# A language-model tower: stack rows sent ahead, feed-forward low parts moved forward, and the token attention's high parts given to ScalarE

## The chip, the cores and the metric

The kernel runs on one core of a Trainium2 chip. A core has five engines with queues of their own: TensorE (PE, matrix products into PSUM, of eight banks), VectorE (DVE), ScalarE (ACT), GpSimd (POOL), and SyncE (SP), which here only issues DMAs. Each executes its own instructions in program order and waits on semaphores for the others. The metric is the device time of one execution of the whole program in microseconds, and less is better.

## The reference

For four sequences of 512 token ids the tower computes a token attention without softmax, a 16-head attention with softmax, and a feed-forward block with a low-rank part made of the sequence's own tokens.

```python
e = jax.nn.one_hot(idx, Vn)                       # [B, 512, 256]
layer_one = jnp.einsum('ts,bsv->btv', pos_embd, e)
attention = jnp.einsum('btv,bsv->bts', e @ Wq.T, layer_one @ Wk.T)
h = jnp.einsum('bts,bsv->btv', jnp.where(causal, attention, 0.0), e @ Wv.T) + 0.001
...
q, k, v = ...                                     # of layernorm(h): 16 heads of 16
attn = softmax(jnp.einsum('bnhd,bmhd->bhnm', q, k) / 4)
h = h + (attn @ v) @ out_w.T + out_b
...
x = layernorm(h)
f = x @ W1.T + scale * jnp.einsum('bsd,bhd->bsh', x, m1) + b1
f = gelu(f)                                       # exact gelu, 1024 wide
h = h + f @ W2.T + scale * jnp.einsum('bsh,boh->bso', f, m2) + b2
```

`m1` and `m2` are products of tokens 1 to 16 of the normalised rows.

## The kernel before, in words

Every value that enters a wide product is held as two parts, a rounded high part (`_h`) and what is missing (`_l`), and the product is three passes: high by high, low by high, high by low. So each tile that leaves PSUM is taken twice: one engine writes the high part (a copy, mostly on ScalarE), then VectorE subtracts it from the bank and writes the low part.

The program is a prologue, which prepares weights and the front of sequence 0, and then one loop over three sequences and a fourth, last pass. Work of the next sequence is folded into the present one. A pass for sequence b holds, on TensorE:

- The attention in 16 steps s (4 groups of 4 heads, 4 key blocks), each with four transposed score products (`scoresT_block`, L1073), exponentials on ScalarE into `probs` (L492), and a product with the values (`weigh_values`, L1086). Beside them run the score products that only serve the row maxima (`scores_for_max`, L1008), each reduced by VectorE (`max_of`, L677). Sixteen maxima make a group; the group's negated maxima are turned (`turn_max`), split into `neg_max_h` and `neg_max_l`, and sent by DMA into two rows of `q_stack` (`stack_max`, L294). `k_stack` and `q_stack` have three slots, filled by DMAs from `qk_h` and `qk_l` (`k_rows` L264, `q_rows` L269), three for the keys and three for the queries of a group.
- In steps 10 to 13 also the token attention of sequence b + 1 (`att_product`, `tok_product`, L887). Product k goes to bank 3 or 4; products 2 and 3 wait until the low part of product 0 or 1 has been taken out of the same bank. VectorE's `att_split` masks (L608), casts the high part (L611) and subtracts the low part (L613). The results are in `hot`.
- The output projection, the queries, keys and values of b + 1, and the normalisation of `h`: residual (L766), statistics (L769, L626, L628) on VectorE, the power on GpSimd (L358), two row tiles normalised by VectorE (L638), two by ScalarE (L516), which needs `shift` (L774).
- The feed-forward in eight chunks k. `up(k)` (L1239, L1243) makes a chunk, ScalarE applies gelu (L535) and writes the high part (L529), VectorE the low part (`hidden_low`, L831), and `down(k)` (L1248) adds it into four output banks. AHEAD is 4: while `down(k)` runs, `up(k + 4)` follows. Into this TensorE also weaves the first 20 score products of sequence b + 1, three a chunk and later two, and VectorE their maxima. The first twelve all use bank 5, so each waits for the maximum before it; the later ones have two banks.
- The tail: the low-rank correction, the queries of b + 2, and the last folded scores, up to 24 (LEAD).

The order on every engine is the order of the Python code; nothing is planned by a scheduler. In the prologue and in the last pass `keep_busy` (L1021) issues products into a spare bank whose results nobody reads. `first_stacks` on SyncE sends the stack rows of groups 0 and 1; after it come the four output DMAs, and the next pass of the loop begins with `stack_max(0)` and the rows of group 2.

## Time and profile before

| | |
|---|---|
| median of 3 runs | 532.1 us (531.76 to 532.19) |
| profiled execution | 530.49 us, of it 528.8 us span |
| TensorE busy, clock granted | 482.2 us (91%), mean 0.98 of full speed |
| VectorE, ScalarE, GpSimd busy | 336.8, 274.8, 60.8 us |
| first row maximum / first transposed score | 48.74 us / 68.41 us |
| the same point of one loop pass to the next | 120.0 us |

The span goes from the first to the last instruction. TensorE's busy share is that of pipelined matmuls, whose modelled ends overlap: a stretch of 100% may still contain waits of some tenths of a microsecond. They are seen in the start times: a product with 512 columns follows another after 0.23 us at full clock. The granted clock is 0.5 in slices 5 and 6 of 40, and full nearly everywhere else.

### The profile page before, as it was taken

To read this page: it belongs to the slowest core of one execution; us is meant where nothing else is said; L and a number is where in the kernel's file an instruction comes from. 1 tells how busy PE (TensorE), PEld (TensorE's weight loads), DVE (VectorE), ACT (ScalarE), POOL (GpSimd) and SP (SyncE) were. 2 spreads that over 40 slices of the span, in tenths; PEclk is the share of its full clock that TensorE was granted. 3 is DMA by queue.
4 is the path that set the end of the run, shared out by engine and by line. 5 is a ranking of instruction groups with operands and counts; after the bars stand their busy time and mean duration, and the time that the engine had idled before them with its cause. 6 is when DMAs were issued, how large, how long until landed. Compare 5 with 4: busy or idle time off the path is not lost.

```text
span 528.8 us, 8224 instructions
## 1 busy us (share of the span) xinstructions
PE 482.2 (91%) x2672; PEld 330.9 (63%) x2672; DVE 336.8 (64%) x710; ACT 274.8 (52%) x485; POOL 60.8 (11%) x84
## 2 busy tenths in 40 slices
PE   4989699999999989999999989999999999998895
PEld 2877455575777755576777755566777765535594
DVE  3764867754766867854856868754856777713524
ACT  6823246665353366665353366655453366684451
POOL 4037000000200320000200320001200320000200
PEclk9999759999999999999999999999999999999998
DMA  8409124000530054000440054000450054000001
GB/s 221 169 1 120 28 32 63 3 1 22 79 42 2 0 100 61 1 1 20 69 50 0 0 100 61 1 1 20 60 59 0 1 101 62 2 1 2 0 1 40
DMA packets 14836, 21.12 MB, mean 40 GB/s; under 512 B 3168, under 2 KB 7136, under 8 KB 14816
## 3 DMA queue, kind: packets, MB, share of 16 engines
q1 hardware_dynamic: 14816, 20.87, 22.8%
q8 instruction: 11, 0.18, 0.2%
q14 instruction: 9, 0.07, 0.1%
HBM read 5.92 MB, written 2.10 MB: 15 GB/s over the span
## 4 chain that ended last, share of the span: by engine, by line
issue 44%; PE 32%; DVE 9%; POOL 5%; DMA 3%; ACT 3%; SPq 2%; DVEq 1%; POOLq 0%
PE bank L1248 9%; PE bank L1239 7%; PE bank L1008 3%; DVE hot L831 2%; PE bank L1086 2%; PE bank L1073 2%; DMA q_stack<-qk_l 2%; POOL w_l L369 2%; POOL rstd L358 2%; POOL h L378 1%; DVE row_max L677 1%; PE bank L1221 1%; PE bank L1021 1%; PE bank L887 1%; DMA probs<-in_wk_dram 1%
## 5 line engine op out<-in xcount | busy, mean ns | idle before, releaser
L677 DVE TENSOR_REDUCE row_max<-bank 128x1 f32<-128x512 f32 x256 | 164.5, 684 | 66.6 <-PE bank L1008 66.4
L492 ACT ACTIVATE probs<-bank 128x512 f32<-128x512 f32 x256 | 137.4, 599 | 81.2 <-PE bank L1073 80.5
L1008 PE MATMUL bank<-k_stack,q_stack 80*128 80x512 f32 x256 | 106.6, 428 | 8.7 <-DMA q_stack<-qk_l 4.4
L1073 PE MATMUL bank<-q_stack,k_stack 98*128 98x512 f32 x256 | 101.0, 434 | 1.7 <-DMA q_stack<-neg_max_l 1.6
L1073 PEld LDWEIGHTS bank<-q_stack,k_stack 98*128 98x128 f32 x256 | 46.6, 193 | 60.2 <-ACT probs L492 34.8
L1086 PE MATMUL bank<-probs,v_ext 128*32 128x512 f32 x512 | 69.0, 612 | 0.7 <-ACT probs L492 0.7
L1008 PEld LDWEIGHTS bank<-k_stack,q_stack 80*128 80x128 f32 x256 | 49.6, 196 | 30.7 <-DVE row_max L677 15.7
L1248 PE MATMUL bank<-w_h,hot 128*128 128x272 f32 x256 | 58.5, 295 | 6.9 <-DVE hot L831 5.5
L1248 PEld LDWEIGHTS bank<-w_h,hot 128*128 128x128 f32 x256 | 43.5, 188 | 13.7 <-issue 11.0
L358 POOL TENSOR_TENSOR rstd<-var_eps,minus_half 128x2 f32<-128x2 f32 (+1 forms) x12 | 9.8, 820 | 284.0 <-DVE var_eps L628 284.0
L1248 PE MATMUL bank<-w_l,hot 128*128 128x272 f32 x128 | 36.9, 288 | 0.0
L535 ACT ACTIVATE probs<-bank,b_col 128x512 f32<-128x512 f32 x32 | 21.8, 681 | 23.9 <-PE bank L1243 23.9
L529 ACT ACTIVATE hot<-probs 128x512 fp32r<-128x512 f32 x32 | 20.2, 632 | 26.6 <-PE bank L1248 26.1
L442 ACT ACTIVATE qk_h<-bank,qk_bias 128x512 fp32r<-128x512 f32 x16 | 10.9, 689 | 42.1 <-PE bank L989 41.8
L831 DVE TENSOR_TENSOR hot<-probs,hot 128x512 fp32r<-128x512 f32 x32 | 21.9, 685 | 14.9 <-PE bank L1248 11.5
L391 POOL TENSOR_TENSOR h<-h,b_row 128x256 f32<-128x256 f32 x16 | 11.4, 737 | 119.5 <-PE bank L1248 100.4
L1248 PEld LDWEIGHTS bank<-w_l,hot 128*128 128x128 f32 x128 | 24.2, 189 | 1.4
L655 DVE TENSOR_TENSOR xT_l<-bank,xT_h 128x512 fp32r<-128x512 f32 x16 | 10.6, 686 | 21.7 <-ACT xT_h L437 21.7
L1239 PE MATMUL bank<-xT_h,w_h 128*128 128x512 f32 x64 | 21.6, 413 | 2.6 <-ACT xT_h L437 1.4
L1086 PEld LDWEIGHTS bank<-probs,v_ext 128*32 128x32 f32 x512 | 10.1, 108 | 19.2 <-ACT probs L492 9.5
L1239 PE MATMUL bank<-xT_h,w_l 128*128 128x512 f32 x64 | 22.0, 395 | 0.0
L1239 PE MATMUL bank<-xT_l,w_h 128*128 128x512 f32 x64 | 19.7, 400 | 0.0
(175 smaller groups left out, 756.9 us busy)
## 6 DMA issues: line engine op xcount, KB each, us to landing
k_stack<-qk_h SPq DMA_DIRECT2D x32, 128.0 KB, 4.2
q_stack<-qk_h SPq DMA_DIRECT2D x32, 128.0 KB, 5.2
k_stack<-qk_l SPq DMA_DIRECT2D x16, 128.0 KB, 3.8
q_stack<-qk_l SPq DMA_DIRECT2D x16, 128.0 KB, 5.3
out_dram<-h SPq DMA_DIRECT2D x16, 128.0 KB, 1.7
probs<-in_idx_dram SPq DMA_DIRECT2D x5, 256.0 KB, 3.1
probs<-in_wqkvT_dram SPq DMA_DIRECT2D x1, 768.0 KB, 6.9
probs<-in_w2T_dram SPq DMA_DIRECT2D x1, 768.0 KB, 9.0
```

The source lines that it names most:

```text
L358: pool.tensor_tensor(rstd[:, first:last], var_eps[:, first:last], minus_half[:, first:last], ALU.pow)\
L391: pool.tensor_tensor(h[:, i, :], h[:, i, :], b2_row[:, :], ALU.add)\
L492: act.activation(probs_ring[:, s % PROBS, i, :], bank[scoresT_bank(n)], ACT.Exp, scale=float(HD) ** -0.5).then_inc(S["exped"], 1)
L529: act.activation(hidT[0][:, k % RING_H, :], gelu[:, k % GELUS, :], ACT.Copy).then_inc(S["hid_h"], 1)
L535: act.activation(gelu[:, k % GELUS, :], bank[UP[k % 3]], ACT.Gelu, bias=b1_col[:, k:k + 1])\
L677: dve.reduce_max(row_max[:, g % 2, at:at + 1], bank[max_bank(n, first)], axis=AX.X)\
L831: dve.tensor_tensor(hidT[1][:, k % RING_L, :], gelu[:, k % GELUS, :], f32(hidT[0][:, k % RING_H, :]), ALU.subtract).then_inc(S["hid_l"], 1)
L1008: pe.matmul(bank[max_bank(n, first)], q_stack[0:80, g % SLOTS, at + P * i:at + P * (i + 1)], k_stack[0:80, g % SLOTS, at:at + T], start=Tr ...
L1073: pe.matmul(bank[scoresT_bank(n)], k_stack[0:STK, g % SLOTS, T * i + P * kb:T * i + P * (kb + 1)], q_stack[0:STK, g % SLOTS, T * i:T * (i ...
L1086: last = pe.matmul(bank[6][VW * i:VW * (i + 1), :], v_ext[:, kb, GH * g + i, :], probs_ring[:, s % PROBS, i, :], start=(kb == 0), stop=(kb ...
L1239: pe.matmul(bank[UP[k % 3]], w1[a][:, j, P * k:P * (k + 1)], xT[c][:, j, :], start=(n == 0), stop=False)
L1248: last = pe.matmul(bank[SUM[i]][:, 0:WX], hidT[a][:, k % (RING_H, RING_L)[a], P * i:P * (i + 1)], w2[c][:, k, :], start=(k == 0 and n == 0 ...
```

## The change

The change has six parts. (1) SyncE: in each triple of stack rows the two DMAs from the high part go first and wait only for it; `stack_max(0)` and the rows of group 2 move from the loop's beginning into `first_stacks`, ahead of the four output DMAs. (2) Feed-forward on VectorE: the low part of chunk k + 1 is taken before the last of chunk k's maxima. (3) The normalisation of `h` is done in two halves of two row tiles, statistics and power apart; the two low parts `qk_l` follow it. (4) The token attention's high part is a ScalarE copy, in the prologue as in the loop, where it stands behind exponentials 42, 44, 46 and 48. (5) Prologue: statistics and normalisation read PSUM directly; all four query and key products, and the whole front of sequence 1, stand ahead of the first scores; of the feed-forward weights' high parts ScalarE makes the copies later; `keep_busy` is 14 instead of 22, the block of 12 is gone, and each of the 24 first score products is followed by one such product instead. (6) VectorE takes `mix_l` of sequence 1 ahead of the first maxima and four more maxima ahead of `qk_l` 2 and 3.

```diff
-                for k in range(NH):
-                    hidden_low(k)
-                    if more:
-                        for n in (range(3 * k, 3 * k + 3) if k < 4 else range(4 + 2 * k, 6 + 2 * k) if k < NH - 1 else ()):
-                            max_of(wait_next, n)
+                hidden_low(0)
+                for k in range(NH - 1):
+                    beside = () if not more else range(3 * k, 3 * k + 3) if k < 4 else range(4 + 2 * k, 6 + 2 * k)
+                    for n in beside[:-1]:
+                        max_of(wait_next, n)
+                    hidden_low(k + 1)
+                    for n in beside[-1:]:
+                        max_of(wait_next, n)
...
             def first_stacks(wait):
-                wait("qk_h", 1)
-                wait("qk_l", 1)
-                k_rows(0)
-                wait("qk_h", 2)
-                wait("qk_l", 2)
-                q_rows(0)
-                k_rows(1)
-                q_rows(1)
+                for g in range(2):
+                    k_rows(wait, g)
+                    q_rows(wait, g)
+                stack_max(wait, 0)
+                k_rows(wait, 2)
+                q_rows(wait, 2)
...
+                        if more and n in range(GH * ATT_STEP + 2, GH * ATT_STEP + 10, 2):
+                            att_high(wait_next, (n - GH * ATT_STEP) // 2 - 1, ATT)
...
                 if more:
                     for k in range(NT):
-                        att_split(wait_next, k, ATT)
+                        att_mask(wait_next, k, ATT)
+                        att_low(wait_next, k, ATT)
...
-                for i in range(NT):
-                    wait("bias_added", i + 1)
-                    wait("proj_sum", i + 1)
-                    dve.tensor_tensor(h[:, i, :], bank[PROJ[i]][:, 0:D], h[:, i, :], ALU.add).then_inc(S["resid"], 1)
-                for i in range(NT):
-                    wait("resid", i + 1)
-                    dve.bn_stats(stats[:, i, :], h[:, i, :])
-                variance("h", 0, NT)
-                if more:
-                    qk_low(wait_next, 0)
+                for half in range(2):
+                    for i in (2 * half, 2 * half + 1):
+                        wait("bias_added", i + 1)
+                        wait("proj_sum", i + 1)
+                        dve.tensor_tensor(h[:, i, :], bank[PROJ[i]][:, 0:D], h[:, i, :], ALU.add)\
+                            .then_inc(S["resid"], 1)
+                    for i in (2 * half, 2 * half + 1):
+                        wait("resid", i + 1)
+                        dve.bn_stats(stats[:, i, :], h[:, i, :])
+                    variance("h", 2 * half, 2 * half + 2)
                 wait("h_rstd", 1)
...
             first("v_made", NT)
             first("qk_l", 2)
-            keep_busy(7, 12)
             for n in range(MG):
                 scores_for_max(0, 0, n, True)
-                if n in (2, 6):
-                    second("ev_made", 3 + n // 6)
-                if n in (2, 4, 6, 8):
-                    qk_half(2 + (n - 2) // 4, (n - 2) // 2 % 2)
-                if n in (10, 12):
-                    mix_product(second, (n - 10) // 2, MIX_FIRST)
+                keep_busy(7, 1)
             turn_max(first, 0)
             first("max_l", 1)
             for n in range(MG, LEAD):
                 scores_for_max(0, 0, n)
+                keep_busy(7, 1)
```

First place: VectorE in the feed-forward of a loop pass. `hot<-probs,hot` is a chunk's low part, `row_max<-bank5` a maximum of the next sequence, REGISTER_ALU the count for a wait. Before, from the low part of chunk 0:

```order
L831 TENSOR_TENSOR hot<-probs,hot 128x512
L221 REGISTER_ALU
L677 TENSOR_REDUCE row_max<-bank5 128x1
L221 REGISTER_ALU
L677 TENSOR_REDUCE row_max<-bank5 128x1
L221 REGISTER_ALU
L677 TENSOR_REDUCE row_max<-bank5 128x1
L221 REGISTER_ALU
L831 TENSOR_TENSOR hot<-probs,hot 128x512
L221 REGISTER_ALU
L677 TENSOR_REDUCE row_max<-bank5 128x1
```

and now:

```order
L858 TENSOR_TENSOR hot<-probs,hot 128x512
L221 REGISTER_ALU
L689 TENSOR_REDUCE row_max<-bank5 128x1
L221 REGISTER_ALU
L689 TENSOR_REDUCE row_max<-bank5 128x1
L221 REGISTER_ALU
L858 TENSOR_TENSOR hot<-probs,hot 128x512
L221 REGISTER_ALU
L689 TENSOR_REDUCE row_max<-bank5 128x1
L221 REGISTER_ALU
L689 TENSOR_REDUCE row_max<-bank5 128x1
```

The low part of chunk 1 stood behind three maxima and now stands behind two; the third follows it.

Second place: SyncE's queue at the end of a loop pass. The last row of the next sequence's group 1 (`q_stack<-qk_l`) stands ahead of the outputs (`out_dram<-h`), and the maxima (`neg_max`) and the rows of group 2 open the next pass. Before, the end of the pass, and then its beginning:

```order
L269 DMA q_stack<-qk_l 16x4x512
L221 ISA
L315 ISA
L315 DMA out_dram<-h 128x256
L315 ISA
L315 DMA out_dram<-h 128x256
L221 REGISTER_ALU
L315 ISA
L315 DMA out_dram<-h 128x256
L315 ISA
L315 DMA out_dram<-h 128x256
```

```order
L294 DMA q_stack<-neg_max_h 1x16x128
L294 DMA q_stack<-neg_max_l 1x16x128
L221 REGISTER_ALU
L264 DMA k_stack<-qk_h 16x4x512
L264 DMA k_stack<-qk_l 16x4x512
L264 DMA k_stack<-qk_h 16x4x512
L269 DMA q_stack<-qk_h 16x4x512 x2
L269 DMA q_stack<-qk_l 16x4x512
```

and now, in one piece:

```order
L278 DMA q_stack<-qk_l 16x4x512
L286 DMA q_stack<-neg_max_h 1x16x128
L286 DMA q_stack<-neg_max_l 1x16x128
L221 REGISTER_ALU
L269 DMA k_stack<-qk_h 16x4x512 x2
L269 DMA k_stack<-qk_l 16x4x512
L221 REGISTER_ALU
L278 DMA q_stack<-qk_h 16x4x512 x2
L278 DMA q_stack<-qk_l 16x4x512
L221 ISA
L317 ISA
L317 DMA out_dram<-h 128x256
```

The eight DMAs of the maxima and of group 2 have passed the four output DMAs.

Third place: ScalarE in steps 10 and 11 of the attention. `probs<-bank` is an exponential, `hot<-bank` a high part of the token attention. Before:

```order
L492 ACTIVATE probs<-bank0 128x512
L221 REGISTER_ALU
L492 ACTIVATE probs<-bank1 128x512
L221 REGISTER_ALU x2
L492 ACTIVATE probs<-bank2 128x512
L221 REGISTER_ALU
L492 ACTIVATE probs<-bank0 128x512
L221 REGISTER_ALU
```

and now:

```order
L502 ACTIVATE probs<-bank0 128x512
L221 REGISTER_ALU
L465 ACTIVATE hot<-bank3 128x512
L221 REGISTER_ALU
L502 ACTIVATE probs<-bank1 128x512
L221 REGISTER_ALU x2
L502 ACTIVATE probs<-bank2 128x512
L221 REGISTER_ALU
L465 ACTIVATE hot<-bank4 128x384
L221 REGISTER_ALU
L502 ACTIVATE probs<-bank0 128x512
```

Behind every second exponential stands a copy that waits for VectorE's mask of the same product.

## Rows read from the trace of the kernel before

**Rows 1.** The page's slices: TensorE clock granted, in tenths of full speed.

```profile
PEclk9999759999999999999999999999999999999998
```

**Rows 2.** Timeline of TensorE, feed-forward: start us, duration us, instruction, [idle before <-releaser].

```profile
273.25 0.50 PE L1008 MATMUL bank<-k_stack,q_stack 80*128 80x512 f32 x1
...
273.94 0.37 PE L1248 MATMUL bank<-w_h,hot 128*128 128x272 f32 x1 [0.19 <-DVE hot L831]
...
277.64 0.50 PE L1008 MATMUL bank<-k_stack,q_stack 80*128 80x512 f32 x1
...
288.93 0.40 PE L1008 MATMUL bank<-k_stack,q_stack 80*128 80x512 f32 x1
...
289.81 0.37 PE L1248 MATMUL bank<-w_h,hot 128*128 128x272 f32 x1 [0.48 <-ACT hot L529]
```

**Rows 3.** Timeline of VectorE, feed-forward, the same stretch.

```profile
276.89 0.69 DVE L677 TENSOR_REDUCE row_max<-bank 128x1 f32<-128x512 f32 x1 [0.60 <-PE bank L1008]
...
277.50 0.68 DVE L831 TENSOR_TENSOR hot<-probs,hot 128x512 fp32r<-128x512 f32 x1
...
288.98 0.68 DVE L831 TENSOR_TENSOR hot<-probs,hot 128x512 fp32r<-128x512 f32 x1
```

**Rows 4.** Timeline of ScalarE, feed-forward: the high part of chunk 2.

```profile
270.12 0.63 ACT L529 ACTIVATE hot<-probs 128x512 fp32r<-128x512 f32 x1
```

**Rows 5.** Timeline of TensorE where an attention begins.

```profile
190.15 0.97 PE L1073 MATMUL bank<-q_stack,k_stack 98*128 98x512 f32 x3 [0.68 <-DMA q_stack<-neg_max_l]
...
190.97 0.72 PE L1008 MATMUL bank<-k_stack,q_stack 80*128 80x512 f32 x2
...
196.06 0.51 PE L1073 MATMUL bank<-q_stack,k_stack 98*128 98x512 f32 x1
...
197.58 0.50 PE L1008 MATMUL bank<-k_stack,q_stack 80*128 80x512 f32 x1 [1.01 <-DMA q_stack<-qk_l]
```

**Rows 6.** Timeline of SyncE's queue at that boundary.

```profile
185.03 2.03 SPq L315 DMA_DIRECT2D out_dram<-h  x4
...
187.65 0.57 SPq L294 DMA_DIRECT2D q_stack<-neg_max_h  x1
...
192.24 0.60 SPq L269 DMA_DIRECT2D q_stack<-qk_l  x1
```

**Rows 7.** Timeline of VectorE at that boundary.

```profile
182.91 0.75 DVE L661 SCALAR_TENSOR_TENSOR qk_l<-bank,qk_bias,qk_h 128x512 fp32r<-128x512 f32 x1
...
190.14 0.69 DVE L601 TENSOR_TENSOR tokT_l<-bank,tokT_h 128x512 fp32r<-128x512 f32 x1 [0.57 <-ACT tokT_h L429]
```

**Rows 8.** Timeline of TensorE, token attention's fourth product.

```profile
230.19 0.23 PE L887 MATMUL bank<-xT_h,tokT_h 128*128 128x128 f32 x1
```

**Rows 9.** Timeline of VectorE, second low part of the token attention.

```profile
228.58 0.56 DVE L613 TENSOR_TENSOR hot<-bank,hot 128x384 fp32r<-128x384 f32 x1
```

**Rows 10.** Timeline of ScalarE, the exponentials beside it.

```profile
229.03 2.21 ACT L492 ACTIVATE probs<-bank 128x512 f32<-128x512 f32 x4 [1.72 <-PE bank L1073]
```

**Rows 11.** Timeline of GpSimd, two columns and four columns of the inverse deviation.

```profile
237.82 0.73 POOL L358 TENSOR_TENSOR rstd<-var_eps,minus_half 128x2 f32<-128x2 f32 x1 [46.42 <-DVE var_eps L628]
...
255.98 1.01 POOL L358 TENSOR_TENSOR rstd<-var_eps,minus_half 128x4 f32<-128x4 f32 x1 [13.87 <-DVE var_eps L628]
```

**Rows 12.** Windows: us, each engine's busy us (instructions), TensorE clock, DMA share, GB/s.

```profile
60.00:61.00 1.00, 0.65 (x2) 0.33 (x2) 0.98 (x3) 0.00 (x0) 0.00 (x0) 0.78 0.00 0
```

**Rows 13.** Timeline of TensorE, prologue and first attention.

```profile
27.44 5.16 PE L1021 MATMUL bank<-toep_h 128*128 128x512 f32 x22
...
68.41 1.48 PE L1073 MATMUL bank<-q_stack,k_stack 98*128 98x512 f32 x3
...
77.23 0.68 PE L1073 MATMUL bank<-q_stack,k_stack 98*128 98x512 f32 x1
```

**Rows 14.** Timeline of VectorE, prologue.

```profile
48.74 6.67 DVE L677 TENSOR_REDUCE row_max<-bank 128x1 f32<-128x512 f32 x11 [6.98 <-PE bank L1008]
...
60.02 0.28 DVE L682 SCALAR_TENSOR_TENSOR neg_max_l<-bank,neg_max_h 16x128 fp32r<-16x128 f32 x1 [0.67 <-ACT neg_max_h L447]
```

161 lines of the change are left out of this document (94 added, 67 removed).

## The prediction

> **What bounds the kernel now.** I read the page's slices first: TensorE is busy nearly everywhere, and its clock is granted in full except between about 60 and 77 us [rows 1]. A busy share near full says little here, since modelled ends overlap, so I went on to the chain of waits, where the pair "low part on VectorE, then the down products" repeats in every feed-forward, and then to the timelines of TensorE, stage by stage, looking for start times further apart than the products need. A 512-column product needs 0.235 us (22 fillers in 5.16 us, [rows 13]). TensorE sets the end, and what it loses is in four places: behind the low parts of the feed-forward, behind DMAs where an attention begins, behind the normalisation, and in the prologue. An edit is worth what it takes from these.
>
> **1. Feed-forward low parts.** Take chunks 1 and 2 [rows 2]. The score product at 273.25 has been issued by 273.48, and the down products of chunk 1 start only at 273.94: 0.46 us lost. The same product of the next chunk starts at 277.64, so a chunk takes 4.39. On VectorE the low part that ends this wait begins when the third maximum, started at 276.89, lets go at 277.50 [rows 3]. What it needs from ScalarE has long been there: the high part of chunk 2 ended at 270.75 [rows 4], nearly 7 us before. The change puts the low part ahead of that maximum, into the time in which VectorE is idle because the score has not come. It then ends before 276.9, and the maximum starts as before. Four chunks have this wait. In chunks 5 to 7 two maxima stand there: the score product at 288.93 is issued by 289.17 and the down products start at 289.81, 0.64 lost, for a low part begun at 288.98 [rows 2, 3]. There the row names ScalarE as the releaser; both had ended within 0.1 us of each other, and I take the low part, as the high part that TensorE needs for that chunk is older. Three such chunks. Per feed-forward 4 x 0.46 + 3 x 0.64 = 3.76; I take 3.7, as the tail behind it gets a little tighter on VectorE. The fourth sequence has no scores folded in and gains nothing. 3 x 3.7 = **11.1 us less**. What is late next: in the first chunks the score of the next maximum (all in one bank: the maximum begun at 276.89 ends at 277.57, and the next score starts at 277.64, a margin of 0.07). Bounds: nothing gained if that margin is overdrawn by as much as was won, and 11.3.
>
> **2. SyncE's order.** The loop's first transposed score waits 0.68 us for the maxima's DMA, and the first score of group 2 waits 1.01 us for the last row of that group, sent at 192.24 [rows 5, 6]. The outputs, from 185.03 on, stood ahead of both. Moved ahead, group 2's last row waits only for the low part that ends at 183.66 [rows 7], goes out near 185 and lands, with the 5.3 us that this row takes before (192.24 to 197.58, [rows 5, 6]), near 190, ahead of the score that would follow the product at 196.06 [rows 5]. The outputs are then issued when VectorE has made them, within some tenths of before, so what waits for them on GpSimd loses nothing. The second wait goes in full, with 0.1 for the pipelining: 1.1 x 3 = **3.3 less**. The first does not: after three transposed scores TensorE waits for the second low part on VectorE, begun at 190.14 and ended at 190.83, and goes on at 190.97 [rows 5, 7]. That stays: I take 0.1 x 3 = **0.3 less**; bounds 0 and 0.68 each.
>
> **3. Token attention's high parts.** A cast leaves VectorE, which is not late there, and a copy enters ScalarE's queue behind exponentials. The fourth product, at 230.19, waits for the second low part, which today ends at 229.14 [rows 8, 9]. Now the copy of product 1 stands behind exponential 44, which cannot start before 229.03 [rows 10]. Four of these take 2.21, so one hands over after about 0.54: copy from 229.55 to 230.05, low part 0.56 on VectorE [rows 9], ready at 230.65. TensorE then waits 0.46 that it does not wait now. The later copies delay exponentials by half a microsecond, but TensorE needs those three scores later. 0.46 x 3 = **1.4 more**. Bounds: 0 (if exponential 44 is earlier) and 1.0 a pass, a copy's length more.
>
> The Trainium skill speaks against this part: "ScalarE: Activation LUTs", in its rules for kernel authors, sends plain elementwise work to VectorE. By that rule the copy would be the slower one and the wait up to its bound of 1.0, 3.0 in all instead of 1.4. The rows do not bear it out for a source in PSUM: four exponentials of 512 columns, the same pass through ScalarE, take 0.55 each from start to start [rows 10], and VectorE's subtraction of 384 takes 0.56 [rows 9].
>
> **4. Halved normalisation.** GpSimd's power on two columns takes 0.73, on four 1.01 [rows 11]: 0.28 less on the path of the second half. Against it the second half's residual waits behind a pair of short instructions of the first, an estimated 0.4 from what the statistics of a half cost. ScalarE's two tiles, the later ones, thus come 0.1 later, and TensorE's turns need all four. 0.1 x 4 = **0.4 more**; bounds -0.3 and +0.5 each.
>
> **5. Prologue.** Fewer fillers, masks and low parts interleaved with ScalarE's copies, and statistics from PSUM bring the first query product some 4 us forward. But all the work that was woven between the first sixteen scores now stands ahead of them, and the low part of sequence 1's mix ahead of the first maximum. Adding the products up, the first maximum starts at 49.2, against 48.74 [rows 14]. From there sixteen maxima run without gaps, at 6.67 / 11 = 0.61 each, 9.7 in all; the turn and the split take another 0.7, and the low part of the maxima starts at 59.6 instead of 60.02 [rows 14]. Then eight maxima (4.9), two low parts of 0.75 and 0.45 for the first score: the end is at 66.7, and the first transposed score, queued one maximum earlier, at 66.1 instead of 68.41 [rows 13]: 2.3 less.
>
> Then the clock. It fell to half at about 60.6 [rows 12], after TensorE had stood for want of maxima, and was at half while it worked from 68.41 to 77.23, 8.82 us [rows 13]. The same instructions at full clock in the next sequence take 190.15 to 196.06, 5.91 [rows 5]. One filler behind each of the 24 first scores keeps TensorE near 0.47 of each 0.61 us. I take it that the clock holds: 2.9 less. Together **5.2 less**; bounds 0.5 (the clock falls as before and the fillers, 0.43 each at half clock, hold the scores up) and 6.
>
> The Trainium skill says in "TensorE: Matmul & The Clock Gate", on the clock gate, that the throttled state is the default and activity releases it. By it these fillers would pay the 2.9 and the term is 5.2; by what the trace shows of the same stretch, where full-rate work right ahead did not prevent the fall, it would be 2.3.
>
> **Sum.** -11.1 - 3.3 - 0.3 + 1.4 + 0.4 - 5.2 = -18.1. The profiled execution of 530.49 becomes 512.4. The median of the runs is 532.1, 1.6 above that execution; so **514.0 us**.
>
> **Rivals.** (a) The clock falls again: 2.9 is missing, 516.9. For it: the pause for turning and splitting the maxima stays, about 1.5 us with one small product in it. Against: more work on both sides. (b) The margin of 0.07 in the feed-forward is overdrawn, and TensorE waits for the maximum that now stands behind the low part: half of the 11.1 comes back, 519.5. For it: single bank, three maxima a chunk. Against: the maximum's own score comes after the low part has begun. (c) The low parts are no bound at all in chunks 5 to 7, ScalarE being the releaser that the row names: 3 x 3 x 0.64 = 5.8 missing, 519.8. (d) Slower: the feed-forward closes a circle. VectorE stands at low part k + 1 for ScalarE's high part, the maximum stands behind it, TensorE's next score behind that, and the down products that would free ScalarE behind the score. Each of 21 places then costs a low part and a maximum, 1.37, instead of the 0.46 to 0.64 of today: 21 x 0.83 = 17 more, against 7.0 less from the rest: 542. It decides from the point where the high part is later than the chunk's second-last maximum; it is now nearly 7 us early [rows 3, 4], so this is nearly excluded.
>
> **How the numbers follow.** The forecast has 0.50, (a) 0.20, (b) 0.11, (c) 0.09, (d) 0.02; 0.05 that two terms miss together and little more than half is gained, near 522, and 0.03 that all of it is smaller than can be told, or a loss of another kind. The range runs from 510, where the terms reach their good bounds, to 521, which leaves out only the last cases and the end of (b) and (c). A measurement of this kernel can tell about 0.2% from no change, 1.1 us. Faster by more: 0.95; within: 0.02; slower: 0.03.
>
> **What would show it.** In the trace after: chunks of the first kind start 3.9 us apart, not 4.39, and of the second 2.1, not 2.7; down products with no idle time from VectorE. The first score of group 2 follows its neighbour without a DMA as releaser; the wait at a pass's first score is gone, and one for `mix_l` stands three products later. The fourth token product shows about half a microsecond from VectorE. The clock has no 0.5 near 60 to 77, and the first transposed score stands near 66. The time from one pass to the next falls from 120.0 to 115.8. Wrong it is if the passes shorten by under 3 us, or if the prologue gives under 2.

## The result, and the profile after

The changed kernel takes 517.06 us (median of 4 runs, 512.97 to 518.24) against 532.14 (531.76 to 532.61): the ratio is 0.970, with an interval of 0.965 to 0.976. Measured again in six runs on another occasion, it took 515.57 (512.95 to 519.49) against 531.7, ratio 0.968 (0.965 to 0.971). The forecast was 514.0, with a range of 510 to 521. The profiled execution took 518.24, its span 516.5; it is the slowest of the four. The ratios leave out a run that is more than 1.5% above the fastest of its kernel, which happens once, in experiment 3.

The page of the changed kernel, the clock in 40 slices and the group of the down products:

```profile
PEclk9999859999999979999999999999999999999998
L1281 PE MATMUL bank<-w_h,hot 128*128 128x272 f32 x256 | 56.9, 289 | 0.0
```

The down products have no idle time ahead of them any more. The clock row has two low places where the kernel before had one [rows 1]: the prologue's stayed, and a new one stands at the first boundary between passes.

The timeline of TensorE in a feed-forward of the changed kernel (start us, duration us, instruction, idle before and releaser):

```profile
389.75 0.50 PE L1038 MATMUL bank<-k_stack,q_stack 80*128 80x512 f32 x1
390.09 0.29 PE L1281 MATMUL bank<-w_h,hot 128*128 128x272 f32 x1
...
393.71 0.50 PE L1038 MATMUL bank<-k_stack,q_stack 80*128 80x512 f32 x1
...
397.66 0.40 PE L1038 MATMUL bank<-k_stack,q_stack 80*128 80x512 f32 x1
...
399.64 0.40 PE L1038 MATMUL bank<-k_stack,q_stack 80*128 80x512 f32 x1
```

Chunks of the first kind start 3.96 apart (389.75 to 393.71, 4.39 in [rows 2]), of the second 1.98 (397.66 to 399.64). The first down product follows its score after 0.34, where it was 0.69 before [rows 2]. In the kernel before, the chunk of the second kind that starts at 288.93 [rows 2] ends 2.71 later:

```profile
291.64 0.39 PE L1008 MATMUL bank<-k_stack,q_stack 80*128 80x512 f32 x1
```

VectorE in the changed kernel, beside the first kind:

```profile
388.31 0.68 DVE L858 TENSOR_TENSOR hot<-probs,hot 128x512 fp32r<-128x512 f32 x1
389.00 0.69 DVE L689 TENSOR_REDUCE row_max<-bank 128x1 f32<-128x512 f32 x1
```

The low part runs first, the maximum behind it ends at 389.69, and the next score starts at 389.75: the margin that the prediction had from [rows 2, 3] (0.07) is the same.

At the second boundary, where the clock stays at full, TensorE:

```profile
302.30 0.91 PE L1106 MATMUL bank<-q_stack,k_stack 98*128 98x512 f32 x3
303.95 0.73 PE L1038 MATMUL bank<-k_stack,q_stack 80*128 80x512 f32 x2 [0.74 <-DVE tokT_l L613]
...
309.05 0.50 PE L1106 MATMUL bank<-q_stack,k_stack 98*128 98x512 f32 x1
309.39 0.40 PE L1038 MATMUL bank<-k_stack,q_stack 80*128 80x512 f32 x1
```

The first transposed scores wait for no DMA; three products later there is a stand of 0.74 us for `tokT_l`, the name under which the trace has the low part of the mix; and the first score of group 2, at 309.39, follows its neighbour after 0.34 with no idle time, where 1.01 us stood before [rows 5]. SyncE's queue has the last row of group 2 ahead of the outputs:

```profile
297.57 0.59 SPq L278 DMA_DIRECT2D q_stack<-qk_l  x1
298.45 1.99 SPq L317 DMA_DIRECT2D out_dram<-h  x4
```

The windows of the changed kernel around its two falls (us; busy us of PE, PEld, DVE, ACT, POOL with instructions; TensorE clock; DMA share; GB/s):

```profile
61.00:62.00 1.00, 1.00 (x3) 0.70 (x4) 1.00 (x2) 0.00 (x0) 0.00 (x0) 0.84 0.06 14
75.00:76.00 1.00, 1.00 (x6) 0.39 (x3) 0.00 (x0) 0.00 (x0) 0.00 (x0) 0.83 0.00 0
188.00:190.00 2.00, 2.00 (x6) 1.41 (x6) 2.00 (x4) 1.44 (x3) 0.67 (x1) 0.50 0.00 0
```

Between the first two rows the clock is 0.50, from 61.7 to 75.3; the third row lies in the second stretch, 188.0 to 194.8. That one begins 2.1 us behind the stand of the first boundary:

```profile
185.84 0.49 PE L1038 MATMUL bank<-k_stack,q_stack 80*128 80x512 f32 x1 [0.74 <-DVE tokT_l L613]
```

A pass is read off GpSimd's second half of the inverse deviation, one row a pass:

```profile
135.15 0.82 POOL L360 TENSOR_TENSOR rstd<-var_eps,minus_half 128x2 f32<-128x2 f32 x1 [1.23 <-DVE var_eps L640]
...
253.26 0.83 POOL L360 TENSOR_TENSOR rstd<-var_eps,minus_half 128x2 f32<-128x2 f32 x1 [1.23 <-DVE var_eps L640]
...
368.70 0.82 POOL L360 TENSOR_TENSOR rstd<-var_eps,minus_half 128x2 f32<-128x2 f32 x1 [1.23 <-DVE var_eps L640]
```

The first period is 118.11, the second 115.44. In the first lies the stretch at half clock, 6.8 us long, which costs 2.67. The stand of 0.74 is the same at both boundaries (185.84 and 303.95). Before, both periods are 120.0, and no boundary has such a stretch.

Where the 12.25 us between the two profiled executions come from follows from such rows. Before, they stand at 135.93 (ahead of the first period), the periods are 120.05, 119.89 and 113.08, and 39.85 follow. After: 135.15, 118.11, 115.44, 108.25, 39.55. So the prologue and first attention give 0.8, the first period 1.9, the second 4.5, the third 4.8, the tail 0.3.

### The profile page after: what moved, and what is told of

It reads as the page before. It is cut to its first block, busy times and chain, and to the rows that moved or that the text cites. A ratio compares the mean times of both kernels' runs of the same rounds, so it can differ in the third digit from the quotient of the medians.

```text
span 516.5 us, 8240 instructions
## 1 busy us (share of the span) xinstructions
PE 482.6 (93%) x2676; PEld 333.0 (64%) x2676; DVE 329.5 (64%) x698; ACT 280.3 (54%) x501; POOL 63.6 (12%) x88
## 4 chain that ended last, share of the span: by engine, by line
PE 76%; DVE 7%; DMA 5%; ACT 5%; issue 3%; SPq 3%; POOL 1%; DVEq 1%; ACTq 0%; POOLq 0%
PE bank L1106 11%; PE bank L1038 11%; PE bank L1119 10%; PE bank L1272 9%; PE bank L1281 9%; PE bank L918 6%; DMA q_stack<-qk_l 4%; PE bank L1019 4%; PE bank L944 3%; DVE row_max L689 3%; PE bank L936 2%; PE bank L954 2%; PE bank L1194 2%; PE bank L1002 1%; SPq L269 1%
## 5 line engine op out<-in xcount | busy, mean ns | idle before, releaser
L1038 PE MATMUL bank<-k_stack,q_stack 80*128 80x512 f32 x256 | 109.7, 432 | 5.9 <-DVE tokT_l L613 2.1
L1106 PE MATMUL bank<-q_stack,k_stack 98*128 98x512 f32 x256 | 102.1, 438 | 0.1
L1281 PE MATMUL bank<-w_h,hot 128*128 128x272 f32 x256 | 56.9, 289 | 0.0
L360 POOL TENSOR_TENSOR rstd<-var_eps,minus_half 128x2 f32<-128x2 f32 x16 | 11.7, 729 | 273.7 <-DVE var_eps L640 273.7
L547 ACT ACTIVATE probs<-bank,b_col 128x512 f32<-128x512 f32 x32 | 21.8, 682 | 23.9 <-PE bank L1276 23.9
L1119 PEld LDWEIGHTS bank<-probs,v_ext 128*32 128x32 f32 x512 | 10.2, 109 | 19.6 <-issue 8.8
```

The costliest lines, as they stand in the source:

```text
L547: act.activation(gelu[:, k % GELUS, :], bank[UP[k % 3]], ACT.Gelu, bias=b1_col[:, k:k + 1])\
L1038: pe.matmul(bank[max_bank(n, first)], q_stack[0:80, g % SLOTS, at + P * i:at + P * (i + 1)], k_stack[0:80, g % SLOTS, at:at + T], start=Tr ...
L1106: pe.matmul(bank[scoresT_bank(n)], k_stack[0:STK, g % SLOTS, T * i + P * kb:T * i + P * (kb + 1)], q_stack[0:STK, g % SLOTS, T * i:T * (i ...
L1119: last = pe.matmul(bank[6][VW * i:VW * (i + 1), :], v_ext[:, kb, GH * g + i, :], probs_ring[:, s % PROBS, i, :], start=(kb == 0), stop=(kb ...
L1281: last = pe.matmul(bank[SUM[i]][:, 0:WX], hidT[a][:, k % (RING_H, RING_L)[a], P * i:P * (i + 1)], w2[c][:, k, :], start=(k == 0 and n == 0 ...
```

## The experiments

In each, the passes are read off the same rows of GpSimd as above, since a period is free of the prologue and shows a stretch at half clock by its length. The kernel before was run beside each: medians of 532.3, 531.16 and 531.7 on three occasions, 41 runs in all, each with a mean granted clock of 0.980 or 0.981.

**1. The feed-forward's order alone**, in the kernel before:

```
-for k in range(NH):
-    hidden_low(k)
-    ... all maxima of chunk k
+hidden_low(0)
+for k in range(NH - 1):
+    ... all but the last maximum of chunk k
+    hidden_low(k + 1)
+    ... the last maximum of chunk k
```

> The kernel before with one edit: in the feed-forward each low part on VectorE stands ahead of the last maximum of its chunk, nothing else. Theory (low part is what the down products waited for): chunk starts 3.96 us apart in the first four chunks instead of 4.39 and 1.98 instead of 2.70 in the next three, so 4 x 0.43 + 3 x 0.72 = 3.9 a pass, at most 3 x 3.9 = 11.6 us less: 520.5 to 521.5, and a pass of 116.2 instead of 120.0. Rival (ScalarE's high part was the bound in chunks 5 to 7, and another edit of the change freed them): those chunks stay at 2.70 and the time is about 526.5. The clock between 60 and 77 us stays as it was, at half.

Measured: 520.98 (519.98 to 521.32), ratio 0.978 (0.976 to 0.980), periods of 116.03, 115.87 and 109.17. TensorE in the feed-forward:

```profile
275.22 0.50 PE L1011 MATMUL bank<-k_stack,q_stack 80*128 80x512 f32 x1
...
279.18 0.50 PE L1011 MATMUL bank<-k_stack,q_stack 80*128 80x512 f32 x1
...
283.13 0.40 PE L1011 MATMUL bank<-k_stack,q_stack 80*128 80x512 f32 x1
...
285.11 0.40 PE L1011 MATMUL bank<-k_stack,q_stack 80*128 80x512 f32 x1
```

3.96 for a chunk (275.22 to 279.18); from 283.13 on 1.98 for a chunk of two scores. The theory holds, 4.0 a pass and 12.0 in all by the periods; the rival, ScalarE as the bound in chunks 5 to 7, falls with the 1.98.

**2. SyncE's order alone**, in the kernel before: `first_stacks` also sends group 0's maxima and group 2's rows, and so stands ahead of the outputs as in the change.

> The kernel before with SyncE's order of the change alone: the next sequence's maxima and the rows of group 2 go out ahead of the outputs. Theory: the wait of 1.01 us ahead of the first score of group 2 goes, the wait of 0.68 at the pass's first transposed score turns into one of 0.6 for the second low part of the mix: 1.2 a pass, 3.6 in all, 528.5. Rival (the DMA wait was hidden behind the maxima that pace this stretch): under 0.5 a pass and 531. A second thing to read: whether TensorE's clock falls at a pass boundary, as it did once in the changed kernel. If it is the short break at the new wait that lets it fall, it can fall here too and the runs spread by about 2.5 us; if not, they lie within 1 us.

Measured: 529.24 (527.38 to 531.92, 10 runs), ratio 0.996 (0.993 to 0.998), periods of 118.71, 118.64 and 112.27: 1.3, 1.3 and 0.8 shorter, 3.4 in all, with 2.3 (1.0 to 3.5) by the ratio. The theory had 3.6. TensorE at the boundary:

```profile
191.34 0.73 PE L1010 MATMUL bank<-k_stack,q_stack 80*128 80x512 f32 x2 [0.74 <-DVE tokT_l L603]
...
196.76 0.40 PE L1010 MATMUL bank<-k_stack,q_stack 80*128 80x512 f32 x1
```

The new stand of 0.74 is here, the one of 1.01 ahead of group 2's first score (196.76) is gone. The third thing is in the runs: seven have a mean clock of 0.980, and 527.4 to 529.5 us; three have 0.970, and 531.4 to 531.9. The kernel before had no such run in 41. By the mean clock this edit alone brings, in some executions, more time at half: 0.010 of some 530 us is an estimated 10 us. That it lies at the boundary, as in the changed kernel's trace, wasn't seen here, since the profiled execution was one of the seven.

**3. The changed kernel with VectorE's casts in the loop:**

```
-if more and n in range(GH * ATT_STEP + 2, GH * ATT_STEP + 10, 2):
-    att_high(wait_next, (n - GH * ATT_STEP) // 2 - 1, ATT)      # ScalarE
+dve.tensor_copy(att[0][:, ...], bank[ATT[k]][:, P * k:T])       # VectorE, between mask and low part
```

> The changed kernel with the token attention's high parts of the loop made by VectorE again, as before the change; all else as changed. Theory (term 3: the copy stands behind exponential 44 and delays the fourth product by 0.46): 0.46 x 3 = 1.4 less than the changed kernel, a clean pass of 115.0 instead of 115.44. Rival (the delay is taken back later, since VectorE is now short of the time that the four casts took): a pass of 115.44 or more, and the same time. By the medians alone the two can only be told apart if the clock falls equally often, so the pass without a fall is what counts.

Measured: 514.17 (median of four runs, three at 513.75 to 514.35 and one at 522.51, which the ratio leaves out), ratio 0.965 (0.963 to 0.967). The run at 522.51 has a mean clock of 0.964, the other three 0.987, so it spent some 24 us more at half, by estimate. The fourth token product in the changed kernel, and what it waits for on VectorE:

```profile
341.43 0.64 PE L1106 MATMUL bank<-q_stack,k_stack 98*128 98x512 f32 x2
342.38 0.33 PE L918 MATMUL bank<-xT_h,tokT_h 128*128 128x128 f32 x1 [0.30 <-DVE hot L625]
```

```profile
341.76 0.56 DVE L625 TENSOR_TENSOR hot<-bank,hot 128x384 fp32r<-128x384 f32 x1 [1.80 <-ACT hot L465]
```

VectorE's second low part waits for ScalarE's copy, begun at 341.25 behind an exponential begun at 340.75, and ends at 342.32; the product starts at 342.38. With the casts on VectorE the same product follows with no idle time:

```profile
223.82 0.23 PE L919 MATMUL bank<-xT_h,tokT_h 128*128 128x128 f32 x1
```

```profile
249.99 0.82 POOL L360 TENSOR_TENSOR rstd<-var_eps,minus_half 128x2 f32<-128x2 f32 x1 [1.23 <-DVE var_eps L638]
...
364.95 0.82 POOL L360 TENSOR_TENSOR rstd<-var_eps,minus_half 128x2 f32<-128x2 f32 x1 [1.23 <-DVE var_eps L638]
```

The period is 114.96, 0.48 less than the changed kernel's 115.44. Other executions bear it out: periods without a fall are 115.38 to 115.47 in experiments 4, 7 and 9, where ScalarE makes the copies, and 114.95 and 114.97 in experiment 8, where VectorE does. The theory holds, 1.4 in all by the periods. The first period of this execution is 116.46, as its clock was at half from 137.7 to 141.1 us, behind the stand of 0.71 for ScalarE's normalised tile. That is one more stretch that the kernel before doesn't have, although it has a stand of 0.70 at the same place.

**4. Fillers around the turn of the maxima:**

```
+keep_busy(7, 5)
 turn_max(first, 0)
+keep_busy(7, 3)
 first("max_l", 1)
```

> The changed kernel with 5 more unused products ahead of the turn of the first sixteen maxima and 3 behind it, in the time in which TensorE stands for VectorE: they cost nothing if they fit in the pauses of 1.2 and 0.7 us. Theory (the clock falls because of that stand): it stays at full between 60 and 77 us, the weighted values of the first step end 2.7 us earlier, 514.3 if the passes are as in the changed kernel. Rival (the clock falls for what lies further back, the sparse stretch since the start, or for no reason that a few products can mend): half clock from about 62 to 75 as before, 517 plus up to 0.4 for the products.

Measured: 517.94 (515.59 to 519.61), ratio 0.972 (0.969 to 0.976). TensorE in the prologue:

```profile
62.85 0.51 PE L1038 MATMUL bank<-k_stack,q_stack 80*128 80x512 f32 x1 [0.54 <-DVE row_max L689]
...
64.76 0.80 PE L1038 MATMUL bank<-k_stack,q_stack 80*128 80x512 f32 x1 [0.71 <-DVE row_max L689]
```

The score behind the turn starts at 59.68 (59.71 in the changed kernel), so the eight products cost nothing. The clock falls at 64.7 instead of 61.7, behind the two stands that are left (0.54 and 0.71), and is at half for 10.2 us instead of 13.7. Neither the theory nor the rival had that: the fall is moved, not removed, and the new fall at the boundary came again (187.6 to 194.4). GpSimd's row ahead of the first period comes 0.45 earlier (134.70), and the time shows no gain.

**5. The prologue alone**, in the kernel before (loop, SyncE's order, feed-forward and normalisation as before).

> The kernel before with the prologue of the change alone (order, fillers, statistics from PSUM, the first sequence's high parts on ScalarE); loop, SyncE's order, feed-forward and normalisation as before. By the trace of the changed kernel the first weighted values stand 1.7 us earlier (75.56 instead of 77.23) although the clock is at half: so 1.7 less, 530.6, with passes of 120.0 as before and half clock from about 62 to 76. If the clock holds here, 3 us less than that: 527.5. Rival (the new boundary fall of the changed kernel comes with the earlier recovery in the prologue, not with the loop's new order): a second half-clock stretch near 190 here too, a first pass of over 122 and a time above 531.

Measured: 525.72 (525.37 to 528.42), 5.4 less by the medians, and 4.7 less by the ratio, 0.991 (0.988 to 0.994), with an interval of 3.2 to 6.2. The theory had 1.7. TensorE:

```profile
66.67 1.10 PE L1099 MATMUL bank<-q_stack,k_stack 98*128 98x512 f32 x3
...
72.61 0.50 PE L1099 MATMUL bank<-q_stack,k_stack 98*128 98x512 f32 x1
```

The first transposed scores are at 66.67, as in the changed kernel (66.91), but the weighted values of the first step are over at 72.61, not at 75.56: the clock fell at 60.4 and was back at 67.2. The periods are 120.00, 119.89 and 112.78, and no boundary has a fall, which speaks against the rival. By this trace the first weighted values come 4.6 earlier, GpSimd's row 4.8 (131.16 against 135.93). So this prologue can give 4.6 to 5.4, near the forecast's 5.2, with a stretch of 6.8 us at half; in the changed kernel the same instructions had one of 13.7 us. What decides between the two lengths stays open: it isn't the prologue's own code.

**6. The halved normalisation alone**, in the kernel before.

> The kernel before with the normalisation ahead of the feed-forward done in two halves, nothing else. The forecast priced it at 0.1 more a pass, 0.4 in all; the trace of the changed kernel has 5.06 us from the first residual to ScalarE's first tile against 4.81 before, so this theory says 0.25 x 4 = 1.0 more, 533.2, a pass of 120.25. Rival (the first half's early end gives TensorE its first two turns sooner and pays for it): 120.0 or less, and the same time.

Measured: 532.81 (531.33 to 534.41, 10 runs), ratio 1.003 (1.002 to 1.004). VectorE's first residual and ScalarE's first tile:

```profile
252.82 0.77 DVE L768 TENSOR_TENSOR h<-bank,h 128x256 f32<-128x256 f32 x2 [0.79 <-PE bank L1164]
```

```profile
257.87 1.09 ACT L517 ACTIVATE xn<-h,shift,rstd 128x256 f32<-128x256 f32 x2 [1.17 <-DVE shift L778]
```

5.05 us from the one to the other; in the kernel before 4.81 (252.41 to 257.22). The second half's statistics are ready 0.43 later than those of the whole (3.92 against 3.49 us behind the first residual), and the power on two columns takes 0.82 there, 0.19 less than on four [rows 11]. So ScalarE's tile is 0.24 later, which would be 1.0 for four passes, as this theory had it. But the periods, 120.16 and 120.10 against 120.05 and 119.89, are only 0.1 and 0.2 longer: not all of the delay reaches the end of a pass. The time is 1.6 more, with an interval of 0.9 to 2.3, and what more than the periods it holds isn't shown.

**7. A dense prologue**, in the changed kernel: besides 4 and 3 fillers around the turn, 2 and 3 ahead of the fifth and seventh of the next scores, and half a product more behind each score.

```
 scores_for_max(0, 0, n, True)
 keep_busy(7, 1)
+keep_busy(7, 1, 256)          # 256 columns
 ...
+if n in (FFN_MAX, FFN_MAX + 2):
+    keep_busy(7, 2 if n == FFN_MAX else 3)
```

> The changed kernel with the stands of the prologue filled throughout: besides 4 and 3 unused products around the turn of the maxima, 2 and 3 ahead of the fifth and seventh of the next scores, where 0.54 and 0.71 us stood empty, and half a product (256 columns) behind each of the 24 scores that VectorE paces at 0.6 us. Theory (a fall comes from a stand a few microseconds ahead of it; in the last kernel it came at 64.9, behind the two stands left): no half clock between 60 and 77 us, the weighted values of the first step over near 73.0 instead of 75.56 + 1.9, 2.7 us less than the changed kernel, with what the passes do unchanged. Rival (the chip lowers the clock here whatever stands in these 15 us): half clock again, and up to 1 us more than the changed kernel, since the fillers then take 0.43 and 0.22 each.

Measured: 521.39 (515.95 to 521.93, 6 runs), ratio 0.982 (0.980 to 0.984). Windows of the profiled execution, the prologue and the first boundary:

```profile
60.00:77.00 17.00, 16.93 (x78) 10.18 (x78) 14.22 (x25) 6.99 (x15) 0.00 (x0) 1.00 0.25 49
180.00:200.00 20.00, 19.17 (x83) 10.65 (x85) 13.40 (x22) 12.05 (x23) 2.80 (x4) 0.83 0.24 50
```

In this execution the clock holds at 1.00 in the prologue. GpSimd's row ahead of the first period stands at 132.76 instead of 135.15, but the two executions did not start alike. The first two products of the same line, in the changed kernel and then here:

```profile
11.03 0.73 PE L936 MATMUL bank<-hot,g_mat_h 128*128 128x512 f32 x2 [0.93 <-DVE g_mat_l L596]
```

```profile
10.96 1.22 PE L936 MATMUL bank<-hot,g_mat_h 128*128 128x512 f32 x2 [0.93 <-DVE g_mat_l L596]
```

The products behind them start 0.23 apart in the changed kernel and 0.43 here, which is the lower level of the clock. The record of the granted clock begins at 10.5 us there and at 14.9 here; ahead of it the profile gives 1.00, so neither the windows nor a run's mean clock show this. It costs 1.3 us: the first maximum stands at 50.37 instead of 49.06. Counted from the first maximum, GpSimd's row comes after 82.39 us instead of 86.09, so the fillers gain 3.7 in this prologue, more than the 2.7 of this theory and the 2.9 of the forecast. Experiments 1, 3, 9, 11 and 12 were profiled with such a late start too, the others with the early one.

The fall at the boundary is there again. The time is the surprise. Two runs have a mean clock of 0.989 and 516.0 us; four have 0.977 and 521.3 to 521.9, and none of them is the profiled one. By their mean clock they have more at half, but where, the runs don't show. That the clock holds in the prologue is shown for the profiled one of these six executions.

**8. Fillers in both places, and VectorE's casts:** the last kernel with the edit of experiment 3 and

```
 if (s, i) == (0, 2):
+    keep_busy(7, 3)
     wait_next("mix_l", ND)
```

> The last kernel, with three more unused products at each boundary of the passes, ahead of TensorE's wait for the second low part of the mix (0.74 us long), and with the token attention's high parts made by VectorE again. Theory (both falls come from stands): clock 1.00 from 40 us to the tail, passes of 115.0, 115.0 and 108.1, and 517.1 - 2.7 (prologue) - 2.7 x 0.8 (the boundary falls that most runs of the changed kernel have) - 1.4 = 511 to 510.5, all runs within 1 us. Rival (the fall only moves to the next stand, as it stood at 137 us, behind ScalarE's normalisation, in the kernel with VectorE's casts): one stretch of half clock of 4 to 8 us at another place, and 513 to 514 with a spread of over 2 us.

Measured: 512.82 (510.85 to 515.66, 6 runs), ratio 0.967 (0.964 to 0.970). TensorE at the boundary:

```profile
181.10 0.87 PE L1052 MATMUL bank<-toep_h 128*128 128x512 f32 x3
182.00 0.72 PE L1039 MATMUL bank<-k_stack,q_stack 80*128 80x512 f32 x2
```

The stand of 0.74 is filled and costs nothing. The profiled execution has no stretch at half before the tail, periods of 114.97, 114.95 and 108.16, and 510.85 us, which is the theory. But the runs don't lie within 1 us of each other: two of the six have a mean clock of 0.990 instead of 0.996, and 515.5 and 515.7 us. They had some 6 us more at half, by estimate, as the rival has it; no trace shows where.

**9. The changed kernel again.**

> The changed kernel itself, once more and with more rounds, beside the kernels of this call. Theory (its spread of 5.3 us comes from stretches of half clock that some executions have at a pass boundary and others not): 513 to 518 again, in steps that follow the mean granted clock, one more stretch of 7 us at half costing 2.7 us and about 0.007 of the mean clock. Rival (the spread belongs to that chip or hour): all runs within 1.5 us.

Measured: 515.57 (512.95 to 519.49, 6 runs). The mean clocks are 0.990 in the two fastest (512.95 and 513.05), 0.986 and 0.984 in the middle, and 0.976 in the slowest, which is the profiled one: a first period of 118.06 with the fall at the boundary, and a second of 115.38 without. Ordered by time, the ten runs of this kernel have clocks of 0.990 (three), 0.986, 0.984, 0.986, 0.984, 0.980 and 0.976 (two). The theory holds in its order, with two limits. A clock of 0.990 is an estimated 10 us at half, the tail's 4 included, against 24.8 in the first profiled execution: the fastest executions had a short stretch left, not none. And the two at 0.976 differ by 1.25 us with stretches of the same lengths; the slower one had the late start (first maximum at 50.36 instead of 49.06).

**10. The changed kernel without the 24 fillers** behind the first scores.

> The changed kernel without the unused product behind each of the 24 first scores; all else as changed. The forecast rested 2.9 us on these products keeping the clock up, which they did not in the changed kernel. Theory (they do nothing for the clock, and at half clock they make a score take 0.86 us where VectorE needs 0.61): the first transposed score near 66.0 instead of 66.91, half clock as long or longer, up to 17 us as in the kernel before, and a time within 1 us of the changed kernel. Rival (they shorten the stretch at half, as where the prologue stood alone: 7.5 us): here half clock for 17 us, the weighted values of the first step 1 to 2 us later than there, 518 to 519.

Measured: 520.23 (517.68 to 524.09), ratio 0.977 (0.974 to 0.979), 4.7 more than the changed kernel beside it. The page's clock:

```profile
PEclk9999569999999979999999979999999999999898
```

Neither the theory nor the rival was right. The first transposed score comes at 66.63, 0.3 earlier, so the fillers do hold the scores up by that at half clock. But the clock now falls at 51.6, ten microseconds earlier, and stays at half until 75.5, 23.9 us in all. And it falls at both of the first two boundaries (188.2 to 198.4, 307.6 to 314.5) and once more at 485.1: the periods are 119.71 and 118.12. Up to the first weighted values the fillers made no difference in time (75.45 without them, 75.56 with them); what this execution loses lies in the passes, 4.3 and 2.7 us against 115.44. The code of the loop is that of the changed kernel, so how many boundaries have a fall isn't decided by the code there alone.

**11. Experiment 8 with the normalisation in one piece.**

> The kernel with both sets of fillers and VectorE's casts, now also with the normalisation ahead of the feed-forward done in one piece, as before the change. Theory (halving costs 0.15 a pass, 120.16 and 120.10 against 120.05 and 119.89, and 0.2 to 0.3 in the last): passes of 114.8, 0.5 to 0.9 less than with the halves, 510 for an execution with no fall; the fastest of all kernels here. Rival (in the shortened pass the second half's earlier end is worth more than its cost): 115.0 or more and no gain. The spread tells whether falls still come.

Measured: 510.11 (509.80 to 512.00, 5 runs), ratio 0.960 (0.958 to 0.962), the fastest kernel here: 5.5 less than the changed kernel beside it (515.57). The stretch of the prologue and of the first boundary, and two of GpSimd's rows, now of four columns:

```profile
60.00:77.00 17.00, 16.89 (x76) 10.38 (x78) 14.00 (x25) 6.90 (x14) 0.00 (x0) 1.00 0.26 49
180.00:200.00 20.00, 19.88 (x99) 11.53 (x99) 14.64 (x25) 13.14 (x26) 2.83 (x4) 1.00 0.39 67
```

```profile
133.08 1.01 POOL L360 TENSOR_TENSOR rstd<-var_eps,minus_half 128x4 f32<-128x4 f32 x1 [13.86 <-DVE var_eps L637]
...
247.76 1.01 POOL L360 TENSOR_TENSOR rstd<-var_eps,minus_half 128x4 f32<-128x4 f32 x1 [13.87 <-DVE var_eps L637]
```

Periods of 114.68 and 114.75, 0.2 to 0.3 less than with the halves in experiment 8. All five runs have a mean clock of 0.996 or 0.997, and still spread from 509.80 to 512.00; the slowest is the profiled one, with the late start.

**12. The kernel of experiment 11 with two fillers more, ahead of the normalised tiles.**

```
 wait("resid", NT)
+if more:
+    keep_busy(2, 2)
 wait("h_normed", 1)
```

> The last kernel with two unused products more, ahead of TensorE's wait for the normalised tiles (0.70 us long), where one execution of the kernel with VectorE's casts had its clock fall. Theory (falls that are left begin at this stand): all executions at a mean clock of 0.996 and within 1 us of 510. Rival (falls that are left come from elsewhere, or are the chip's own): the same spread as without, some executions 2.5 to 5 us above the fastest.

Measured: 511.22 (509.93 to 512.20, 5 runs), ratio 0.961 (0.959 to 0.963), mean clocks of 0.995 to 0.997, periods of 114.77 and 114.68. That is no different from the kernel without them. The clock is as the theory has it, but it was so in experiment 11 already, so whether this stand matters isn't told apart.

## Why the prediction was right, and where it missed

The total is inside the range, 3.1 us above the forecast. In the profiled executions 18.1 less was forecast and 12.3 less was measured. By the prediction's own signs two things went wrong: the prologue gave under 2 (1.7 at the first weighted values, 77.23 to 75.56), and the first pass shortened by under 3 (1.9). A pass without a fall takes 115.4, forecast 115.8, and that is also what the parts give that were measured alone: 4.0 and 1.3 less, 0.5 and 0.1 to 0.3 more, from 120.0. Step by step:

1. **Feed-forward, -11.1.** Right in mechanism and size. The chunks are 3.96 and 1.98 apart, forecast 3.9 and 2.1; alone the edit gives 12.0 by its periods and 11.6 (10.5 to 12.6) by its ratio. The term was a little small: in chunks 5 to 7 a chunk lost 0.72, not the 0.64 between issue and start. In the first four two small errors cancel. The first down product can't follow its score after 0.23, as the 0.46 supposes, but after 0.34, so 0.35 was lost ahead of it; the rest of the 0.43 is that behind a stand the second down product came 0.21 after the first instead of 0.12. Rivals (b), (c) and (d) didn't happen; the margin of 0.07 held.

2. **SyncE's order, -3.6.** The stand of 1.01 went, and the 0.68 was replaced by 0.74 for the mix's low part, as forecast. Alone: 3.4 by the periods. What the step left out is what the new stand does to the clock. With the new stand the clock falls at the first boundary in both profiled executions of the changed kernel, and that costs 2.7 each time; in experiment 2 three runs of ten have the lower mean clock, and 2 to 4 us more.

3. **ScalarE's high parts, +1.4.** Right: 0.4 to 0.5 a pass by the periods, against 0.46; the wait that the row names is 0.30. The cost is the place in ScalarE's queue, not the copy: exponential, copy of 384 columns and next exponential of the changed kernel start 0.50 and 0.36 apart (rows below), and the copy takes 0.48, while VectorE's subtraction of the same 384 columns takes 0.56. The Trainium skill ("ScalarE: Activation LUTs", rules for kernel authors) sends `add`, `mul` and the like to VectorE, as up to about 3 times faster per element in bf16. Taken as a rule for this copy it gives the right choice of engine, since the pass of experiment 3 is shorter, though for another reason than the speed of the copy.

```profile
340.75 0.60 ACT L502 ACTIVATE probs<-bank 128x512 f32<-128x512 f32 x1 [1.23 <-PE bank L1106]
341.25 0.48 ACT L465 ACTIVATE hot<-bank 128x384 fp32r<-128x384 f32 x1
341.61 1.09 ACT L502 ACTIVATE probs<-bank 128x512 f32<-128x512 f32 x2
```

4. **Halved normalisation, +0.4.** The sign was right. ScalarE's tile comes 0.24 later instead of the forecast's 0.1; the periods are 0.1 to 0.3 longer (experiments 6 and 11 against 8), 0.4 to 1.2 for four. The term that was mis-sized is the power on two columns. It was taken from another place, at 0.73, 0.28 less than on four columns [rows 11]; in its own place it takes 0.82, 0.19 less. The 0.4 estimated for the second half's late statistics was 0.43.

5. **Prologue, -5.2.** Of the two parts the order was right: the first maximum at 49.06 (49.2 forecast), the low part of the maxima at 59.38 (59.6), the first transposed score at 66.91 (66.1). The last is 0.8 late, because the clock had fallen: where it held, in experiment 7, the same score stands at 67.39, which is 66.1 with the 1.3 of the late start taken off.

```profile
49.06 9.65 DVE L689 TENSOR_REDUCE row_max<-bank 128x1 f32<-128x512 f32 x16
59.38 0.28 DVE L694 SCALAR_TENSOR_TENSOR neg_max_l<-bank,neg_max_h 16x128 fp32r<-16x128 f32 x1 [0.67 <-ACT neg_max_h L450]
```

```profile
59.71 0.50 PE L1038 MATMUL bank<-k_stack,q_stack 80*128 80x512 f32 x1 [0.67 <-DVE neg_max_l L694]
...
66.91 1.48 PE L1106 MATMUL bank<-q_stack,k_stack 98*128 98x512 f32 x3
...
75.56 0.50 PE L1106 MATMUL bank<-q_stack,k_stack 98*128 98x512 f32 x1
```

At half clock a score and its filler take 0.86 where VectorE needs 0.61. The step that failed is "I take it that the clock holds". It fell at 61.7, 1.1 us later than before, and the same work up to the first weighted values took 8.65 instead of the 5.9 at full clock. That is rival (a), forecast at 516.9 and given 0.20; the pause it named, for turning and splitting the maxima, is there with 1.05 and 0.67 idle. But filling only that pause moved the fall by 3 us (experiment 4). With fillers in every stand the clock held in the prologue of all four profiled executions (experiments 7, 8, 11, 12). There the term was right in size too: in experiment 7 the first weighted values are over at 73.09, which is 71.8 without the late start, 5.4 us ahead of 77.23, with 5.2 forecast.

The Trainium skill's page "TensorE: Matmul & The Clock Gate", on the clock gate, has the throttled state as the default and activity as what releases it. The direction of that rule is borne out by the profiled executions of four kernels that differ in fillers alone: without fillers the fall comes at 51.6, with one a score at 61.7, with the turn filled too at 64.7, with all stands filled not at all. What the prediction got wrong was to ask whether there are fillers, not how much standing still is left beside them.

A stretch that no step or rival had is the second one, at the boundary: 2.67 of the missing 5.8. The prologue's shortfall is most of the rest: 0.8 gained up to the first of GpSimd's rows, where 4.0 to 4.4 were to be expected there. That is the forecast's 5.2, less the 0.46 of step 3 in the first pass, less the 0.3 to 0.7 by which this row stands later with halves (136.65 in experiment 6 against 135.93; from the first maximum 82.42 in experiment 8 against 82.10 in 11).

That 517.06 lies so near rival (a)'s 516.9 is partly luck. The rival has one fall and no other miss; the runs have a second fall in some executions, and more from the feed-forward than forecast.

**What stays open.** The pieces of the prologue (its order, statistics from PSUM, VectorE's order) were only tried together. The length of a stretch at half differs between kernels with the same prologue instructions: 13.7 (changed, in both profiled executions), 6.8 (experiments 3 and 5); it is 17.1 in the kernel before and in experiments 1, 2 and 6. Why four runs of experiment 7 were at 521 us is open too, as is which of the three edits of experiment 8 ended that. That fillers prevent the fall in the prologue is shown; whether they do so by ending the stands or by making the whole stretch denser isn't, since experiment 7 did both.

At the boundary a stand of this length isn't enough by itself. The seven profiled executions with the stand for the mix's low part (changed kernel, experiments 2, 3, 4, 7, 9 and 10) have it 21 times, at 0.66 to 0.74 us, and six falls behind it, each 2.1 to 2.4 us after TensorE goes on. The three that fill it (8, 11, 12) have none. But the kernel before stands 0.68 and 1.01 us at the same boundary [rows 5], and 0.70 ahead of its normalised tiles, and has no fall at either in its trace, nor have experiments 1, 5 and 6, which keep those stands. What makes the new stand different, its place or what TensorE does around it, wasn't tested; experiments 8, 11 and 12 change more than that wait.

## What to carry to other kernels

Read the distance between two starts of the same repeated product, and put what the next product needs ahead of what merely has its turn: that was worth 4 us a pass here and came out as calculated. When an edit takes a long wait away and leaves a short one, or thins out a stretch in which TensorE is paced by another engine, look at the granted clock of the microseconds behind it, since one stretch at half clock cost twice what SyncE's order gained in a pass; unused products cost nothing where TensorE waits anyway. Before comparing two traces by absolute times, compare them at an early row that the change doesn't touch: here executions differ by 1.3 us at the first maximum, through a start at half clock that no clock figure shows. Price a change of engine by its place in the new queue, and an operation by a row from the same place.

## What the runs showed of the hardware

- A stand of 0.74 us at a boundary, with work all around it, was followed about 2 us later by 6.8 us at the lower level of the clock (1.2 instead of 2.4 GHz), at a cost of 2.7 us; at the next boundary of the same execution it wasn't, and stands of 0.68 and 1.01 us at the boundary of the kernel before were never followed by it.
- At half clock a 512-column product takes 0.43 us from start to start, at full clock 0.235. Where VectorE paces TensorE at 0.6 the lower level costs little by itself: from the first maximum to the low part of the maxima it is 10.42 us in experiment 10, mostly at half, and 10.32 at full clock in the changed kernel. It becomes a cost when a filler beside each score makes 0.86 of the 0.6.
- The start differs between executions of one kernel: products come at the lower level up to 14.8 to 15.8 us in six of fourteen profiled executions, and in the other eight the record of full clock begins at 9.2 to 10.7. It costs 1.3 us and is in no mean clock.
- The mean granted clock of a run tells how long TensorE was at half in all behind the start, not in how many stretches (they last 3.4 to 23.9 us) nor where: 0.997 with none but the tail's, 0.990 at 512.95, 0.976 at 519.49 in the changed kernel.
- The clock also falls in the last 2.5 to 5.4 us of every kernel here.
- GpSimd's power on two columns takes between 0.69 and 0.83 us, 1.01 to 1.04 on four.
